# A projection stage whose eight blocks run as one stream instead of each emptying before the next

**Profiler page.** The page is one execution under the profiler, slowest core; times in us unless marked ns, Lnnn a source line. Parts: engine busy times, 40 slices in busy tenths (PEclk is TensorE's granted clock), DMA queues, the critical chain, the costliest instruction groups (busy, mean ns, idle before and its releaser), DMA issues. The chain is left out here.

```text
span 1883.0 us, 30887 instructions
## 1 busy us (share of the span) xinstructions
PE 1552.8 (82%) x10698; PEld 1098.8 (58%) x10698; DVE 1112.9 (59%) x2342; ACT 746.8 (40%) x1630; POOL 659.1 (35%) x574
## 2 busy tenths in 40 slices
PE   7999952588889889857599999998719999999980
PEld 4455521577778778634267677776615666666650
DVE  5898963556667665424055787777634555555545
ACT  5666640133343334324255454444203333333324
POOL 1545444222222121010034555556442333333320
PEclk9999985689999999878799999999859999999995
DMA  3232346545554533123312322100601111111117
GB/s 97 103 131 97 126 108 168 153 106 137 131 137 110 153 100 97 43 97 140 121 51 79 120 79 96 48 22 14 224 21 34 46 49 46 46 48 46 46 37 267
DMA packets 188843, 177.73 MB, mean 94 GB/s; under 512 B 88359, under 2 KB 147419, under 8 KB 188571
## 3 DMA queue, kind: packets, MB, share of 16 engines
q1 hardware_dynamic: 174075, 148.70, 26.2%
q0 software_dynamic: 10400, 22.95, 3.7%
q10 hardware_dynamic: 4224, 4.19, 0.6%
HBM read 115.68 MB, written 60.11 MB: 93 GB/s over the span
## 5 line engine op out<-in xcount | busy, mean ns | idle before, releaser
L599 DVE SCALAR_TENSOR_TENSOR conv_y<-conv_in,taps,conv_y 128x512 f32<-128x512 f32 x192 | 184.4, 978 | 27.8 <-ACT conv_y L464 23.1
L2318 POOL DMA_INDIRECT y<-o,idx x71 | 83.4, 1174 | 241.8 <-DVE o L2461 234.1
L2397 ACT ACTIVATE xsT<-pX 128x256 f32<-128x256 f32 x71 | 27.3, 384 | 303.3 <-PE pX L2342 303.3
L2353 PE MATMUL pG<-w_gu,xsT 128*128 x284 | 135.5, 600 | 1.2 <-ACT xsT L2397 1.1
L2374 PE MATMUL pD<-late,hT 128*128 x568 | 134.2, 379 | 0.0
L1769 PE MATMUL xQ<-late,last 128*128 128x512 f32 x256 | 126.7, 618 | 8.9 <-ACT late L1925 4.8
L2353 PE MATMUL pU<-w_gu,xsT 128*128 x284 | 133.5, 592 | 0.0
L379 PE MATMUL ps_j<-xnT,w_qkv 128*128 128x512 f32 x256 | 127.0, 632 | 0.0
L1724 POOL TENSOR_TENSOR sc<-sc,den 128x1232 f32<-128x1232 f32 x32 | 72.0, 2251 | 109.2 <-DVE den L2145 109.1
L2374 PEld LDWEIGHTS pD<-late,hT 128*128 128x128 f32 x568 | 102.5, 190 | 11.0
L931 PE MATMUL psM<-con,qk 128*128 128x128 f32 x128 | 24.8, 344 | 94.2 <-DMA qk<-qkvg 47.3
(11 more groups left out here) (320 smaller groups left out, 3699.3 us busy)
## 6 DMA issues: line engine op xcount, KB each, us to landing
qkvg<-tok SPq DMA_DIRECT2D x8, 2048.0 KB, 6.6
qkvg<-gate SPq DMA_DIRECT2D x8, 1024.0 KB, 9.0
step<-step SPq DMA_DIRECT2D x32, 256.0 KB, 4.2
qk<-qkvg SPq DMA_DIRECT2D x32, 256.0 KB, 4.4
vb<-qkvg SPq DMA_DIRECT2D x32, 256.0 KB, 4.6
gt<-qkvg SPq DMA_DIRECT2D x32, 256.0 KB, 2.7
y<-y SPq DMA_DIRECT2D x16, 512.0 KB, 8.8
kT<-kT SPq DMA_DIRECT2D x8, 624.0 KB, 5.7
```

The costliest lines, as they stand in the source:

```text
L599: y = nc.vector.scalar_tensor_tensor(conv_y[m % 4][:], conv_in[b][:, m, k:k + BT], taps[:, m, k:k + 1], conv_y[m % 4][:], ALU.mult, ALU.add)
L2318: nc.gpsimd.indirect_dma_start(out=s["y"].rearrange("t p d -> (t p) d"), out_offset=bass.IndirectOffsetOnAxis(ap=idx[j % 8][:, 0:1], axis= ...
L2353: mm = pe.matmul(to[:], xsT[q][:, c, :], w_gu[:, bass.ds(e, 1), c, k * FF:(k + 1) * FF], start=c == 0, stop=c == KD - 1)
```

**Starting point.**

| what | value |
|---|---|
| timed runs | median 1893.72 us (1892.83 to 1898.6, three runs) |
| profiled execution | 1884.81 us, its span 1883.0 us, mean granted clock 0.907 |
| projection stage within the span | first projection at 19.1 us, last VectorE instruction at 272 us |
| one sum of squares on VectorE (L620) | 2.28 us, 8 of them |
| `rn` to its power on GpSimd (L311) | 5.44 us, 8 of them |
| `tok` scaled on GpSimd (L316) | 3.95 us, 8 of them |
| one `sq` on GpSimd (L298) | 1.9 us, 16 of them |
| `rstd` added and raised (L285, L287) | 0.65 and 1.39 us |
| three taps of one tile on VectorE, 236.5 us on, GpSimd in the power | 2.33 us |
| three taps of one tile on VectorE, 257.3 us on, GpSimd in a `sq` | 3.87 us |
| store of `tok`, 2048 KB: issue to landing | 6.6 us |
| store of `gate`, 1024 KB: issue to landing | 9.0 us |
| stretch 96 to 104 us: PE, DVE busy; clock | 8.00, 7.67 us; 1.00 |
| stretch 104 to 112 us | 5.65, 7.86 us; 0.92 |
| stretch 112 to 120 us | 8.00, 5.05 us; 0.87 |
| stretch 256 to 264 us | 3.15, 7.65 us; 1.00 |

**Reference program.**

```python
mu = jnp.mean(x, -1, keepdims=True)
var = jnp.mean((x - mu) ** 2, -1, keepdims=True)
normed = (x - mu) * jax.lax.rsqrt(var + EPS) * ln_w + ln_b
q = causal_conv_silu(normed @ Wq, conv_q)      # 4 taps along time, then silu
k = causal_conv_silu(normed @ Wk, conv_k)
v = causal_conv_silu(normed @ Wv, conv_v)
beta = jax.nn.sigmoid(normed @ Wb)
g = -jnp.exp(A_log) * jax.nn.softplus(normed @ Wa + dt_bias)
q = l2norm(q.reshape(B, T, H, HK)) * HK ** (-0.5)
k = l2norm(k.reshape(B, T, H, HK))
...
g_out = (normed @ Wg).reshape(B, T, H, HV)
```

**Modification.** In steps 0, 1 and 2 of a block TensorE turns the last three tiles of the block before, and ScalarE takes its last four tiles in steps 0 to 3; only the last block keeps the three or four steps behind its eighth tile. ScalarE normalises the next input at step 1 of a block instead of at step 10 of the one before. VectorE copies a block's logits behind its own first tile, sums the squares of the block before behind its second tile, and makes the layer norm term behind its seventh. GpSimd makes the deviation before the squares of a block. The first pair of blocks is written out, so the loop has two passes.

```diff
@@ -205,7 +205,8 @@
 
         def pairs(eng, body):
 
-            with eng.Fori(0, BLOCKS // 2 - 1) as i:
+            body(0)
+            with eng.Fori(1, BLOCKS // 2 - 1) as i:
                 body(i)
             body(BLOCKS // 2 - 1)
 
@@ -238,8 +239,7 @@
             def stores(i):
                 for b in range(2):
                     n = i * 2 + b
-                    if not const(n):
-
+                    if not const(n) or n < LAST - 1:
                         sp.wait_ge(xT_done, n + 2)
                         sp.dma_start(xin[1 - b][:], x_v[(i * 2 + 2 + 2 * b) % BLOCKS + 1 - b]).then_inc(x_in[1 - b], 16)
                     if n is LAST:
@@ -290,6 +290,7 @@
                 for b in range(2):
                     n = i * 2 + b
 
+                    deviations(n + 2)
                     for k in range(2):
                         pool.wait_ge(tok_taken[0], n * (NCT // 2) + k + 1)
                         pool.wait_ge(tok_taken[1], n * (NCT // 2) + k + 1)
@@ -297,7 +298,6 @@
                         part = tok[b][:, :, k * DK:(k + 1) * DK]
                         nc.gpsimd.tensor_tensor(sq[:, :, k * DK:(k + 1) * DK], part, part, ALU.mult
                                                 ).then_inc(sq_done, 1)
-                    deviations(n + 2)
                     if b == 0:
                         pool.wait_ge(proj_taken[0], n * (NCT // 2) + NCT // 2)
                         pool.wait_ge(proj_taken[1], n * (NCT // 2) + NCT // 2)
@@ -363,7 +363,7 @@
             def projections(i):
                 for b in range(2):
                     n = i * 2 + b
-                    def to_tokens(m):
+                    def to_tokens(n, m):
 
                         pe.wait_ge(conv_done, n * NCT + m + 1)
                         pe.wait_ge(tok_taken[m % 2], n * (NCT // 2) + m // 2)
@@ -372,7 +372,7 @@
                                               conv_y[m % 4][:, t * P:(t + 1) * P], con[:, C_ID:C_ID + P])
                         mm.then_inc(tokT_done[m % 2], 1)
 
-                    for j in range(NCT + 3):
+                    for j in range(NCT + 3 if n is LAST else NCT):
                         if j < NCT:
                             pe.wait_ge(proj_taken[j % 2], n * (NCT // 2) + j // 2)
                             for c in range(KD):
@@ -380,7 +380,9 @@
                                                start=c == 0, stop=c == KD - 1)
                             mm.then_inc(proj_done[j % 2], 1)
                         if 3 <= j:
-                            to_tokens(j - 3)
+                            to_tokens(n, j - 3)
+                        elif not const(n) or n:
+                            to_tokens(n - 1, j + NCT - 3)
                         if j % 2 and j < NCT:
 
                             t = j // 2
@@ -447,7 +449,7 @@
                     if b == 0:
                         act.wait_ge(hist_set, i)
 
-                    def take_tokens(m):
+                    def take_tokens(n, m, b):
                         act.wait_ge(tokT_done[m % 2], n * (NCT // 2) + m // 2 + 1)
                         if m == 0:
                             act.wait_ge(tok_out[b], i * 32)
@@ -455,16 +457,21 @@
                                              ps_t[m % 2][:].rearrange("p (t c) -> p t c", t=BLK),
                                              ACT.Silu).then_inc(tok_taken[m % 2], 1)
 
-                    for j in range(NCT + 4):
+                    for j in range(NCT + 4 if n is LAST else NCT):
                         if j < NCT:
                             act.wait_ge(proj_done[j % 2], n * (NCT // 2) + j // 2 + 1)
                             nc.scalar.activation(conv_in[b][:, j, TAPS - 1:TAPS - 1 + BT], ps_j[j % 2][:], ACT.Copy)
 
-                            act.wait_ge(tokT_done[j % 2], n * (NCT // 2) + max(j // 2 - 1, 0))
+                            if not const(n) or n or j >= 4:
+                                act.wait_ge(tokT_done[j % 2], n * (NCT // 2) + j // 2 - 1)
                             nc.scalar.activation(conv_y[j % 4][:], ps_j[j % 2][:], ACT.Copy,
                                                  scale=taps[:, j, TAPS - 1:TAPS]).then_inc(proj_taken[j % 2], 1)
                         if 4 <= j:
-                            take_tokens(j - 4)
+                            take_tokens(n, j - 4, b)
+                        elif not const(n) or n:
+                            take_tokens(n - 1, j + NCT - 4, 1 - b)
+                        if j == 1 and (not const(n) or n):
+                            normalise(n + 1, 1 - b)
                         if j % 2 and j < NCT:
                             act.wait_ge(gate_done, n * BLK + j // 2 + 1)
                             if j == 1:
@@ -474,8 +481,6 @@
                             x_out(n + 1, 1 - b)
                         if n is LAST and j == 3:
                             gate_exponentials()
-                        if j == NCT + 2:
-                            normalise(n + 2, b)
 
             pairs(act, blocks)
 
@@ -585,6 +590,12 @@
                 norm_terms(b)
             logits_out(0)
 
+            def sums_of_squares(n):
+                dve.wait_ge(sq_done, n * 2 + 2)
+                dve.wait_ge(scaled, n)
+                nc.vector.tensor_reduce(ss[:], sq[:].rearrange("p t (h d) -> p t h d", d=HK), AX_X, ALU.add
+                                        ).then_inc(ss_done, 1)
+
             def blocks(i):
                 for b in range(2):
                     n = i * 2 + b
@@ -600,8 +611,14 @@
                                                                taps[:, m, k:k + 1], conv_y[m % 4][:],
                                                                ALU.mult, ALU.add)
                             y.then_inc(conv_step if k < TAPS - 2 else conv_done, 1)
+                        if m == 0 and (not const(n) or n):
+                            logits_out(n)
+                        if m == 1 and (not const(n) or n):
+                            sums_of_squares(n - 1)
                         if m == 3:
                             moments(n + 2, b, i + 1)
+                        if m == 6:
+                            norm_terms(n + 2)
                         if n is LAST:
                             if m == 0:
                                 gates_begin()
@@ -614,14 +631,8 @@
                             if m == 6:
                                 gates_decay()
 
-                    norm_terms(n + 2)
-                    dve.wait_ge(sq_done, n * 2 + 2)
-                    dve.wait_ge(scaled, n)
-                    nc.vector.tensor_reduce(ss[:], sq[:].rearrange("p t (h d) -> p t h d", d=HK), AX_X,
-                                            ALU.add).then_inc(ss_done, 1)
-                    logits_out(n + 1)
-
             pairs(dve, blocks)
+            sums_of_squares(LAST)
             gates_end()
```

**Estimate beforehand.** The prediction took VectorE, at about 28.4 us a block, as the bound once the seam is gone. Of 23.1 us of waits, 4.2 stay, leaving 18.9 for seven seams; recovering about 16 gives 1878 us, from 1871 to 1887.

**After the run.** Faster: a run takes 1.2% less time than it did.

The kernel with the change took 1873.02 us (median of four runs, 1870.15 to 1875.18) against 1894.55 us for the kernel before on the same chip: a ratio of 0.9882, 95% interval 0.9861 to 0.9904. It is faster by 21.5 us. The profiled execution took 1874.12 us with a span of 1872.3 us; the projection stage's last VectorE instruction ends at 257.8 us of it instead of 272.5.

What follows compares the result with a forecast made beforehand.

Steps and rivals of the forecast that it cites:

- the direction: Whole kernel: chances of 0.88 faster, 0.09 the same and 0.03 slower.
- The wait at the seam and the new pace: Projection stage, between blocks: VectorE's 2.81 us wait goes from a 31.17 us block, leaving VectorE's own work, about 28.4 us.
- Its sum for seven seams: Projection stage: 23.1 us of VectorE waits, less 4.2 us filling at the start, leaves 18.9 us; about 16 us recovered.
- The total: Whole kernel: 1878 us, from 1871 to 1887, with the last block and the later stages keeping their times.
- What the seam was made of: Between blocks: VectorE idles 2.81 us for a projection TensorE could only start once the last three tiles were turned.
- The forecast that the stream would hold the clock: TensorE in the projection stage: clock stayed 1.00 with 3.15 us busy in 8, so short waits should not lower it.
- The moved sums: Inside the next block: sums come some 8.5 us in, deviations near 21, before VectorE asks near 26; moved work looks hidden.
- The strongest way to the other side: GpSimd's chain or stores come late, holding ScalarE and so VectorE some 3.5 us at seven seams, giving 1899 us.

**Why the direction was right and the gain larger than forecast.**

**The main cause.** The change gained because TensorE no longer has to turn a block's last tiles before it projects the first tile of the next (the seam between two blocks). With the turns streamed and the first pair of blocks written out, and VectorE's and GpSimd's order put back, the kernel took 1864.1 us against 1889.2 for the kernel before on the same chip (ratio 0.9850, 0.9823 to 0.9876). The whole change took 1873.0 us against 1894.6 (0.9882, 0.9861 to 0.9904). In the change's trace VectorE's waits for a copied tile fall from 23.1 to 6.4 us in the stage, of which 4.3 us are the filling at the start, and from the third block on there is none.

**The wait at the seam and the new pace: right.** The prediction took VectorE's 2.81 us of idle time out of a block of 31.17 us and expected 28.4 us; the block measured 28.70. It expected about 16 us from the stage; the stage is 14.7 us shorter against one trace of the kernel before and 16.7 us against another, and 11.0 us of either lie in the third to the sixth block. Its sum for seven seams, 18.9 us, was 1.2 us too high: two of the ten waits, 0.72 and 0.50 us, lay within blocks, and the first and the last seam cost only 1.29 and 1.45 us.

**The total: low by 5 us, and not settled.** The prediction let the later stages keep their times and said 1878 us, 16 us of gain, and 21.5 us were measured, with an interval of about 18 to 26 us (1.0 minus 0.9904 and 0.9861, times 1894.55). What the stage does not explain lies behind it. Two traces of the unchanged kernel differ by 12 us in span, over 7 us of it in the delta stage, so the remainder is of the size by which executions differ there. That an earlier end of the projection stage makes the later stages quicker is not seen: in eight traces of seven kernels it ends between 246.5 and 294.5 us, and what follows takes 1610.5 to 1620.9 us, in no order by that end; in the change's own trace it takes 1614.5 us. Where the 5 us come from stays open.

**What the seam was made of: half seen.** The prediction laid the 2.8 us to the order of work alone: last turns, then projection. In the kernel before, the granted clock had been 0.92 and 0.87 in the two stretches of 8 us over this seam; within them it is at TensorE's lower level, 1.2 GHz, behind idle times of 0.73 and 1.62 us with a 0.66 us turn between them (112 to 114 us: busy times of the engines, then the granted clock of 0.50, DMA share and GB/s):

```profile
112.00:114.00 2.00, 2.00 (x4) 0.92 (x3) 0.27 (x2) 0.69 (x3) 1.68 (x2) 0.50 0.00 0
```

Filling those idle times with matmuls whose results nobody uses, and changing nothing in the order, kept the clock at 1.00, made the eight projection matmuls behind the seam take 3.60 us for 5.30, and gave a ratio of 0.9957 (0.9936 to 0.9977), some 5 to 8 us. Of the 7.1 us that four blocks gained by it in the trace, 2.7 us were VectorE's waits and 4.4 us quicker taps, since GpSimd's first square of a block came earlier and fell in part or wholly beside VectorE's layer norm moments. So a part of the wait, 0.9 us of 2.8 at a seam without a table load, was the clock, and the rest of it the order.

The forecast that the stream would hold the clock came true: every stretch of 8 us up to 240 us shows 1.00. Its reason did not hold. The prediction read from one stretch, with TensorE 3.15 us busy at 1.00, that short waits should not lower the clock; at five of the seven seams of the same trace they did, to 0.78 to 0.92 over 8 us, and in the change's last block it is 0.57 from 240 to 248 us with TensorE 4.61 us busy, more than the 3.15 us. The Trainium skill, "TensorE: Matmul & The Clock Gate", section "HAM oscillation — how this bites in real kernels", warns of idle gaps in a loop behind which TensorE starts at the lower clock each time round. This trace agrees that it fell from seam to seam, though each idle time was short.

**The moved sums: the step that fell short.** The prediction counted what moves (the sums of squares, the layer norm terms and GpSimd's deviations) as hidden, and took VectorE's own work as 28.4 us, which the change keeps. Their timing came out nearly as written: the deviation was ready some 6 us before VectorE asked for it (at 126.6 against 132.8 us). As a number, the 28.4 us came out too, at 28.70 with taps of 24.79 us for 24.21. What the prediction missed is that the work did not have to move, and that its length hangs on the order. Moving it without the streamed turns made the kernel slower, 1906.4 against 1889.2 us (ratio 1.0071, 1.0044 to 1.0098): the sum of squares and the logits had filled 2.5 us of the gap of 5.2 us at the seam, and in the middle of the block they, with 0.7 us of longer taps, lengthened it from 31.17 to 34.16 us. With the turns streamed the gap is gone and they have to be paid for at either place, but the order decides when GpSimd's squares run. In the change, as almost wholly in the kernel before, both squares run under taps: those of three tiles take 13.35 us in place of 7. With the turns streamed alone one square runs under the moments, the eight tiles' taps sum to 22.8 us, and the block is 27.16 us. That was not planned in that kernel; its timing happens to fall so. Putting only GpSimd's deviation ahead of the squares in that kernel brought the block back to 28.69 us and the time to 1870.5 us against 1892.2 (0.9886, 0.9855 to 0.9916). Leaving the squares out of the change gave blocks of 26.77 us, bounded by TensorE, and 1859.7 us against 1892.2 (0.9835, 0.9808 to 0.9862). So the second half of the change gave back about 1.5 us a block of what the turns alone gain, as the traces show; the times agree with it, though their intervals overlap a little.

**Why squares stretch taps and not moments.** One square of 1.9 us adds about 1.5 us to VectorE's taps (12.04 against 10.53 us for the twelve of four tiles), and nothing to the moments (1.39 us with a square beside them, 1.40 without). The Trainium skill, "SBUF — State Buffer", section "Who interferes with whom", says that a VectorE instruction with two inputs in SBUF contends with a GpSimd instruction that reads SBUF, and that one with a single input does not. By that rule the taps, which read `conv_in` and `conv_y`, are slowed and the moments, which read `xin` alone, are not; these traces agree. GpSimd's power reads a tile in SBUF too, and beside it the taps of a tile still took 2.33 us; the rule does not tell the two cases apart, and here the measurement decides.

**The strongest way to the other side** was that GpSimd's chain or the stores come late and hold VectorE at every seam. In the change's trace ScalarE waited for a store once, 1.7 us, and VectorE, from 18 us to the end of the projection stage, never for GpSimd.

**What to carry to other kernels.**

When a pipeline drains between blocks, count three things in the gap: the wait itself, the TensorE clock lost behind it, and the side work of the waiting engine that lay in the gap for nothing. Stream the stage that closes the loop first, here TensorE's last turns, and measure it before moving anything else, because the other moves are not needed for it. Once the gap is gone, look where GpSimd's large reads fall: in this kernel a square beside the moments, which read one tile, cost VectorE nothing, and beside taps, which read two, about 1.5 us. And when an experiment gains, sum the wait and the work of the waiting engine apart: here more than half of what the fillers gained in four blocks was not the wait.

**What the runs showed that I had not expected.**

- Behind idle times of 0.73 and 1.62 us, with a turn of 0.66 us between them, the granted clock fell to 0.50, so that the next eight matmuls took 5.30 us for 3.60; 256 and 768 columns of unused matmul kept it at 1.00 and made the kernel faster by 0.43%. In the change a single idle time of 1.70 us left it at 1.00.
- GpSimd's power of 128x32 elements took 5.44 us and left VectorE's taps at 2.33 us a tile, while a square of 1.9 us over 128x1024 made a tile 3.87 us. GpSimd's busy time is no measure of what it costs VectorE. The scaling of 128x2048 elements (about 4 us) cost the taps some 3 us; in these three cases the cost went with how much GpSimd reads.
- ScalarE loaded function tables (1.28 us each) at 80.2, 86.4, 143.8 and 148.7 us in the kernel before, at the starts of two passes of the hardware loop. In every kernel with the first pair of blocks written out none starts between 27 and 220 us. In the kernel with the filled seam such a load shows as a wait of 2.82 us in place of 1.38; in the two traces of the kernel before the waits at those seams (2.82 to 3.46 us) are hardly longer than at the other inner ones (2.77 to 3.50 us).
